# A fused attention and mixture-of-experts layer on eight cores: gating steps among fewer exponentials, the token weights stored from ScalarE, weight loads in another order, the attention output matrix in the y rows' buffer

## The chip, the cores and the metric

The kernel runs on all 8 cores of one Trainium2 chip (trn2), four on each of two dies. Each core works on one sequence of 2048 tokens and reads all weights. The time of a run is device microseconds of the slowest core; a kernel's time is the median over its runs. A trace holds one profiled execution with all eight cores.

## What is computed

The input is layer-normalized, `xn = layernorm(x)`, and the output is `x + attention(xn) + ffn(xn)`, where the second part adds its own `xn`.

- **Attention** has 8 heads and low-rank projections: `c_q = xn @ W_DQ`, `c_kv = xn @ W_DKV` (32 columns each), a shared rotary part of 32, scores scaled by 1/sqrt(160), a softmax over 2048 keys, and an output matrix `W_O` of 1024 by 1024.
- **The mixture of experts** has 8 experts of 1024 to 2048 to 1024 with relu(x wg) * (x wp), then wo. The gates come from router scores over a temperature, three Sinkhorn rounds (subtract the log-sum-exp over the experts, then over the tokens), an exponential and a normalization; the two largest gates of each token are kept:

```
for _ in range(3):
    log_alpha = log_alpha - logsumexp(log_alpha, axis=-1)
    log_alpha = log_alpha - logsumexp(log_alpha, axis=-2)
gates = exp(log_alpha); gates = gates / (sum(gates, axis=-1) + 1e-8)
topk_vals, topk_idx = top_k(gates, 2)
```

The Sinkhorn sum over tokens is over one core's own sequence, so the cores don't talk to each other.

## The kernel before, in words

Everything is written by hand: each engine has its own instruction list, and semaphores order them.

**Stages.** First 16 tiles of 128 tokens are loaded, normalized, transposed and projected. SP stores for each tile the first part of the y rows (line 344) and the bf16 rows `xn_rows` (line 345). Then comes the attention stage: one unit is 4 heads by 512 queries, with 16 key tiles; the loop runs over unit 0 and the first `K1` = 8 key tiles of unit 1. Each key tile has two score products (lines 690, 692), two exponentials on ScalarE (line 1492) and the value products (line 704). Scores and gating use three PSUM slots of two banks in turn: whoever comes next takes the slot used longest ago (`plan`, `take`). After that come the 8 experts. Expert 0 also works off the other key tiles of unit 1, one with each of its first hidden tiles `ft`, and experts 1 to 6 a whole unit each.

**Gating** lies between the exponentials. `GPOS` gives the place of each step within a round, `GLEN` the number of exponentials in a round; `gate_steps(n)` says what follows exponential n on every engine. A1 is an exponential on ScalarE and a row sum on VectorE, A2 a logarithm, a subtraction and a maximum; P1 to P3 are small TensorE products, each behind three filler products; A3 is an exponential, A4 a logarithm; A5 the closing exponential (line 1513), after which VectorE picks the two largest gates (`top2`) and makes the token weights `wr` (line 1196). RK counts the ranks on TensorE, LS builds each expert's list of tokens (line 1179).

**The rows of an expert.** SP stores `wr` behind the `xn_rows` (line 350), and GpSimd gathers up to 544 rows of an expert, with their weights, by its list (`gather_x`, line 434, five gathers each). TensorE transposes them (`x_tile`, line 802), VectorE copies them to SBUF (line 1312). For each `ft` there are 16 up products (line 812); after 16 of them come the down products (`down`, line 845; `down_rest`, line 860). Their results are weighted and added to the rows of y, which GpSimd gathered (`gather_y`, line 446), by VectorE (line 1229), and scattered back (`scatter_y`, line 457). Between the down products stand the transposes of the next expert's rows: after the first, tiles 0 and 1 (`XAT`).

**Weights.** One expert has 12 loads (`load_w`, lines 413 and 423) of 1 MB in SBUF, converted from float32 by GpSimd's DMA queue: 0 to 3 and 4 to 7 are the two halves of the up weights, 8 to 11 the down weights. The ring has 12 slots; load i goes to slot i. In the first stage slots 4 to 9 hold the input tiles (`xin`), until their y stores have landed (`yi`). The attention output matrix `WO` (2 MB) is loaded into slots 8 and 9 (line 500) and used by `out_weights` (lines 732, 736) after `ft` 7, 8 and 9 of expert 0 (`WFT`), in three products.

**GpSimd's order before.** Loads 0 and 1 go between the normalizations, 2 and 3 follow as 0 and 1 land, 4 and 5 when load 2 and all y stores have landed. Then two small steps of the lists, a wait for the stores of `xn_rows`, for `wr` and the lists, the five gathers of expert 0, `WO`, loads 6, 7, 10 and 11. During expert 0: the gathers of expert 1's rows at `ft` 1 to 5, loads 0 to 3 of expert 1 at `ft` 8, loads 8 and 9 of expert 0 once `out_weights` is through, and the y gathers at `ft` 10 to 14:

```
if e == 0 and ft == 9:
    g.wait_ge(m["t_wp"], 3)
    load_w(0, 8)
    load_w(0, 9)
    g.wait_ge(m["v_ls"], 3)
```

The buffer `yg` (128 by 4096 float32, 16 KB a partition) holds the y rows of an expert; before the first gather it holds small weights (`pre`) and a part of the lists (`obh`).

Of the kernel before, what the change touches and what calls it, by code (L numbers as in the profile page):

```python
# [9 lines left out]
BF16 = mybir.dt.bfloat16  # L10
F16 = mybir.dt.float16
I32 = mybir.dt.int32
# [4 lines left out]
D = 1024  # L17
# [14 lines left out]
NW = 12  # L32
# [5 lines left out]
BF = ml_dtypes.bfloat16  # L38

XSLOTS = 12  # L40
SEM_NAMES = (["qc", "qk", "qwo", "qc2", "xw", "xs", "yi", "wt", "sc", "as"]
             + ["x%d" % i for i in range(XSLOTS)]
             + ["al%d" % i for i in range(4)] + ["yg%d" % i for i in range(5)]
             + ["w%d" % i for i in range(NW)]
# [8 lines left out]
                "r_vu", "r_tn", "r_vn", "r_ty", "r_g", "r_pr", "r_vc", "r_vy", "r_y"])  # L53


GPOS = {"A1": 0, "A2": 1, "P1": 2, "P2": 3, "A3": 4, "P3": 5, "A4": 6}
GLEN = 7
A5POS = 3 * GLEN
RKPOS = A5POS + 10
LSPOS = RKPOS + 6  # L60


def gate_steps(n):
    out = []
    if n < 3 * GLEN:
        for nm, o in GPOS.items():
            if n % GLEN == o:
                out.append((nm, n // GLEN))
    if n == A5POS:
        out.append(("A5", 0))  # L70
    if n == RKPOS:
        out.append(("RK", 0))
    if n == LSPOS:
        out.append(("LS", 0))
    return out
# [12 lines left out]


UNIT_OF = {_e: _e + 1 for _e in range(7)}  # L90
K1 = 8

JORD = (0, 4, 1, 2, 3)
XAT = ((0, 1), (), (2, 3), (4,), ())

GFT = ((1, 2, 3, 4, 5), (10, 11, 12, 13, 14))

WFT = (7, 8, 9)

YFT = (5, 6)  # L100

# [21 lines left out]
def plan():  # L123

    where, before, last, order = {}, {}, {}, [0, 1, 2, 3]

    def use(u, allowed):
        k = [x for x in order if x in allowed][0]
        order.remove(k)
        order.append(k)  # L130
        where[u], before[u], last[k] = k, last.get(k), u

    use(("Q", 0), (0, 1, 2))
    for n in range(16 + K1):
        if n % 16 == 0:
            use(("U", n // 16), (3,))
        for n2 in (2 * n, 2 * n + 1):
            use(("S", n2), (0, 1, 2))
            for nm, it in gate_steps(n2):
                if nm[0] == "P" or nm in ("RK", "LS"):  # L140
                    use((nm, it), (0, 1, 2))
        if n == 8:
            use(("Q", 1), (0, 1, 2))
    for j in range(5):
        use(("X", 0, j), (0, 1, 2))
    for e in range(E):
        u = UNIT_OF.get(e)
        kts = key_tiles(e)
        if u is not None and e >= 1:
            use(("U", u), (3,))  # L150
        for ft in range(16):

            g, p = ("G", e, ft), ("P", e, ft)
            use(p, (0, 1, 2))
            where[g], before[g] = where[p], before[p]
            if before[p] is not None and before[p][0] == "P":
                before[g] = ("G",) + before[p][1:]
            if ft < len(kts):
                for p in range(2):
                    use(("S", 32 * u + 2 * kts[ft] + p), (0, 1, 2))  # L160
            if ft % 8 == 7:
                use(("R", e, ft // 8), (0, 1, 2))
            if e == 0 and ft in WFT:
                use(("W", WFT.index(ft)), (0, 1, 2))
            for i in projected(e, ft):
                use(("Y", i), (0, 1, 2))
        for q in range(5):
            use(("O", e, q), (0, 1, 2))
            if q == 0:
                use(("H", e), (0, 1, 2))  # L170
            if q == 2 and next_unit(e) is not None:
                use(("Q", next_unit(e)), (0, 1, 2))
            if e + 1 < E:
                for j in XAT[q]:
                    use(("X", e + 1, j), (0, 1, 2, 3) if q >= 2 else (0, 1, 2))
    return where, before
# [40 lines left out]
def build_nc(T):  # L217
    NT = T // 128
    NB = T // 512
    WHERE, BEFORE = plan()  # L220
# [14 lines left out]
    with contextlib.ExitStack() as stack:  # L235
# [40 lines left out]
        yg = [S["yg"][:, j, :] for j in range(4)]  # L276
        yg.append(S["moe"][:, 16 * CAP + 5 * RW:16 * CAP + 5 * RW + 2 * D].bitcast(F32))
        rs = S["moe"][0:64, 16 * CAP:16 * CAP + 2 * D].bitcast(F32)
        WO = ring[:, 8:10, :].rearrange("p a (c d) -> p (a c) d", d=D)
        xin = ring[:, 4:10, :].rearrange("p a b -> p (a b)").bitcast(F32).rearrange("p (s d) -> p s d", s=XSLOTS)  # L280
        xbk = [S["xT"][:, :, 0:512], S["Eb"].rearrange("p a b -> p (a b)")[:, 0:4096].rearrange(
            "p (c t) -> p c t", c=8)]
# [1 line left out]
        wuqe, wuke, wuve, rw8 = pre[0:33, 0:1024], pre[0:33, 1024:2048], pre[0:33, 2048:3072], pre[0:8, 3072:4096]  # L284
        wuqT = pre[:, 4096:4096 + 8 * 34].rearrange("p (h c) -> p h c", h=8)
        wukT = pre[:, 4400:4400 + 272].rearrange("p (h c) -> p h c", h=8)
        wuvT = pre[:, 4672:4672 + 272].rearrange("p (h c) -> p h c", h=8)
        lav = S["la"].rearrange("p (i e) -> p i e", e=8)
        gexv = S["gex"].rearrange("p (i e) -> p i e", e=8)
        laT = S["la"].rearrange("p (i e) -> p e i", e=8)  # L290
# [39 lines left out]
        def _(q):  # L330
# [10 lines left out]
            for i in range(NT):  # L341

                q.wait_ge(m["p_r"], i + 1)
                q.dma_start(out=dy[i * 128:(i + 1) * 128, :], in_=xin[:, i % XSLOTS, :]).then_inc(m["yi"], 16)
                q.dma_start(out=dxn[i * 128:(i + 1) * 128, 0:D // 2], in_=xn[:, i, :].bitcast(I32)).then_inc(m["xw"], 16)
                if i + XSLOTS < NT:
                    q.wait_ge(m["yi"], 16 * (i + 1))
                    load_x(i + XSLOTS)
            q.wait_ge(m["v_wt"], 3)
            q.dma_start(out=dxn.rearrange("(i p) w -> p i w", p=128)[:, :, D // 2:],  # L350
                        in_=S["wr"].bitcast(I32).rearrange("p (i w) -> p i w", i=NT)).then_inc(m["wt"], 16)
            for b in range(NB):

                q.wait_ge(m["sc"], 80 * (2 * b + 1))
# [3 lines left out]
                for k in range(4):  # L358
                    i = 4 * b + k
                    q.wait_ge(m["v_y"], i + 1)  # L360
                    q.dma_start(out=dy[i * 128:(i + 1) * 128, :], in_=yg[k]).then_inc(m["as"], 16)
            q.wait_ge(m["yi"], 16 * NT)
            q.wait_ge(m["as"], 16 * NT)
            q.wait_ge(m["sc"], 80 * E)

# [30 lines left out]
        def _(g):  # L396
# [77 lines left out]
            load_w(0, 2)  # L474
            g.wait_ge(m["w1"], 16)
            load_w(0, 3)
            g.wait_ge(m["w2"], 16)
            g.wait_ge(m["yi"], 16 * NT)
            load_w(0, 4)
            load_w(0, 5)  # L480


            g.wait_ge(m["t_pj"], NB)
            g.wait_ge(m["v_tk"], 1)
# [12 lines left out]
            g.wait_ge(m["v_ls"], 1)  # L497
            for j in range(5):
                gather_x(0, j)
            g.dma_start(out=WO, in_=dw["wo_attn"].rearrange("(c p) d -> p c d", p=128)).then_inc(m["qwo"], 16)  # L500
            load_w(0, 6)
            load_w(0, 7)
            load_w(0, 10)
            load_w(0, 11)
            for e in range(E):
                xft, yft = (GFT[1], GFT[0]) if e in (2, 4, 6) else GFT
                for ft in range(16):
                    if ft == 8 and e + 1 < E:
                        for i in range(4):
                            load_w(e + 1, i)  # L510
                    if e == 0 and ft == 9:
                        g.wait_ge(m["t_wp"], 3)
                        load_w(0, 8)
                        load_w(0, 9)
                        g.wait_ge(m["v_ls"], 3)
                    if ft in xft and e + 1 < E:
                        g.wait_ge(m["t_g"], 16 * e + ft)
# [51 lines left out]
        def _(t):  # L569
# [214 lines left out]
            for n in range(16 + K1):  # L784
                for p in range(2):
# [1 line left out]
                    if n == 0:  # L787
                        keep_busy(3, 7)
                    gating(2 * n + p)
                if n == 8:  # L790
                    q_proj(1)
                if n > 0:
                    values((n - 1) // 16, (n - 1) % 16)
# [186 lines left out]
        def _(v):  # L980
# [313 lines left out]
                        c0 = S["c0"][32 * dh:32 * dh + 1, :]  # L1294
                        v.tensor_tensor(c0, bank(2 * k + dh)[0:1, :], c0, ALU.add).then_inc(m["v_pre"], 1)

            evac_q(0, WHERE[("Q", 0)])
            v.wait_ge(m["v_tm"], 2 * NB)
            d1(0)
            for n2 in range(32 + 2 * K1):  # L1300
                if n2 == 17:
                    evac_q(1, WHERE[("Q", 1)])
                gating(n2)
                if n2 == LSPOS:
                    scatter_lists(WHERE[("LS", 0)])
                    finish_unit(0)

            def evac_rows(e, j):
# [137 lines left out]
        def _(s):  # L1446
# [48 lines left out]
            def gating(n2):  # L1495
                for nm, it in gate_steps(n2):
# [14 lines left out]
                    if nm == "A5":  # L1511
                        s.wait_ge(m["v_g"], 30)
                        s.activation(out=S["gex"], in_=S["la"], func=AF.Exp).then_inc(m["s_g"], 1)

            for n2 in range(32 + 2 * K1):
                exp(n2)
                gating(n2)
                if n2 == 33:
                    s.wait_ge(m["t_pv"], 16)
                    s.activation(out=S["ucp"], in_=bank(6), func=AF.Copy).then_inc(m["s_uz"], 1)  # L1520
# [102 lines left out]
```

## Time and profile before

| | us |
|---|---|
| median of 3 runs | 1064.38 (1063.21 to 1066.95) |
| profiled execution, its own time | 1063.66 |
| its span, slowest core (6) | 1062.1 |
| fastest core (7) | 1052.0 |
| TensorE busy (core 6) | 989.9, 93% |
| VectorE, ScalarE, GpSimd busy | 349.1, 381.4, 220.0 |
| DMA: GpSimd's queue, share of 16 engines' span | 75.7% |
| DMA: SP's queue | 11.0% |

A span runs from a core's first instruction to its last, and the times in the rows below are counted from the span's start. PE is TensorE, DVE VectorE, ACT ScalarE, POOL GpSimd. An engine's line gives the start, the duration, and in brackets how long the engine had been idle before it and what released it.

### The profile page before, as it was taken

To read this page: it belongs to the slowest core of one execution; us is meant where nothing else is said; L and a number is where in the kernel's file an instruction comes from. 1 tells how busy PE (TensorE), PEld (TensorE's weight loads), DVE (VectorE), ACT (ScalarE), POOL (GpSimd) and SP (SyncE) were. 2 spreads that over 40 slices of the span, in tenths; PEclk is the share of its full clock that TensorE was granted. 3 is DMA by queue.
4 is the path that set the end of the run, shared out by engine and by line. 5 is a ranking of instruction groups with operands and counts; after the bars stand their busy time and mean duration, and the time that the engine had idled before them with its cause. 6 is when DMAs were issued, how large, how long until landed. Compare 5 with 4: busy or idle time off the path is not lost.

```text
span 1062.1 us, 16842 instructions; the slowest of 8 cores (1052.0 to 1062.1 us)
## 1 busy us (share of the span) xinstructions
PE 989.9 (93%) x6283; PEld 410.2 (39%) x6283; DVE 349.1 (33%) x554; ACT 381.4 (36%) x472; POOL 220.0 (21%) x245
## 2 busy tenths in 40 slices
PE   5687769959999999999999999999999999999996
PEld 2332233424333443344333443344334433344442
DVE  5942711306131341125221621143212611162331
ACT  3756835100345215530545035512453055401110
POOL 4320240311311131211211231123021132111111
PEclk8988889979999999999999999999999999999999
DMA  9699799999699879968999979977998899697921
GB/s 266 201 253 242 109 143 178 135 208 171 158 232 168 181 165 189 170 119 174 199 225 198 152 159 191 179 114 171 216 202 182 177 152 196 128 193 171 216 70 64
DMA packets 79159, 186.38 MB, mean 175 GB/s; under 512 B 7615, under 2 KB 7871, under 8 KB 79039
## 3 DMA queue, kind: packets, MB, share of 16 engines
q0 software_dynamic: 65056, 146.72, 75.7%
q1 hardware_dynamic: 14016, 38.50, 11.0%
q8 instruction: 55, 0.90, 0.3%
q14 instruction: 32, 0.26, 0.1%
HBM read 250.44 MB, written 38.86 MB: 272 GB/s over the span
## 4 chain that ended last, share of the span: by engine, by line
PE 84%; DMA 6%; DVE 5%; issue 3%; ACT 0%; POOL 0%; DVEq 0%; SPq 0%; POOLq 0%; ACTq 0%
PE psum L812 41%; PE psum L845 21%; PE psum L690 6%; PE psum L704 5%; DMA s_ring<-wexp 3%; PE psum L822 3%; PE psum L802 2%; DVE s_bst L1022 2%; DMA xn_rows<-s_wr 1%; PE psum L714 1%; PE psum L860 1%; DMA s_ring<-x 1%; DVE s_yg L1229 1%; PE psum L609 1%; PE psum L572 0%
## 5 line engine op out<-in xcount | busy, mean ns | idle before, releaser
L812 PE MATMUL psum<-s_xT,s_ring 128*128 128x512 bf16 x2048 | 461.2, 380 | 0.8 <-DVE s_xT L1312 0.8
L1492 ACT ACTIVATE s_Eb<-psum 128x1024 bf16<-128x1024 f32 x256 | 248.3, 1025 | 164.0 <-PE psum L692 164.0
L812 PEld LDWEIGHTS psum<-s_xT,s_ring 128*128 128x128 bf16 x2048 | 191.7, 98 | 260.3 <-issue 43.0
L845 PE MATMUL psum<-s_ring,s_moe 128*128 128x512 bf16 x1024 | 231.6, 384 | 12.3 <-DMA s_ring<-wexp 12.3
L1358 DVE TENSOR_TENSOR s_moe<-s_rl,psum 128x512 bf16<-128x512 bf16 x128 | 88.0, 688 | 436.5 <-PE psum L812 436.5
L1532 ACT ACTIVATE s_rl<-psum 128x512 bf16<-128x512 f32 x128 | 76.4, 597 | 337.8 <-PE psum L812 337.7
L845 PEld LDWEIGHTS psum<-s_ring,s_moe 128*128 128x128 bf16 x1024 | 98.2, 99 | 134.9 <-issue 24.1
L690 PE MATMUL psum<-s_qt,s_P 64*128 64x512 bf16 x256 | 81.7, 391 | 1.8 <-ACT s_cs L1510 1.0
L692 PE MATMUL psum<-s_qt,s_kk 64*128 64x512 bf16 x256 | 81.9, 392 | 0.0
L413 POOL DMA_DIRECT2D s_ring<-wg x32 | 25.4, 798 | 249.8 <-PE psum L822 223.2
L457 POOL DMA_INDIRECT y<-s_yg,s_lsts x32 | 31.6, 989 | 207.1 <-DVE s_yg L1229 207.1
L1229 DVE SCALAR_TENSOR_TENSOR s_yg<-psum,s_wl,s_yg 128x1024 f32<-128x1024 f32 x32 | 41.0, 1282 | 95.8 <-PE psum L845 95.6
L434 POOL DMA_INDIRECT s_moe<-xn_rows,s_lst x40 | 38.5, 962 | 118.0 <-PE psum L812 105.0
L704 PE MATMUL psum<-s_Eb,s_ckt 128*32 128x512 bf16 x512 | 52.7, 402 | 6.1 <-ACT s_Eb L1492 4.7
L446 POOL DMA_INDIRECT s_yg<-y,s_lst x32 | 30.7, 961 | 125.1 <-PE psum L812 84.0
L704 PE MATMUL psum<-s_Eb,s_cb 128*32 128x512 bf16 x512 | 51.4, 391 | 0.0
L1546 ACT ACTIVATE s_moe<-psum 64x1024 f32<-64x1024 f32 x8 | 8.2, 1021 | 101.9 <-PE psum L860 101.9
L690 PEld LDWEIGHTS psum<-s_qt,s_P 64*128 64x128 bf16 x256 | 15.6, 94 | 62.3 <-issue 61.9
L802 PE MATMUL psum<-s_cb,s_moe 128*128 128x128 bf16 (+1 forms) x320 | 26.9, 234 | 9.9 <-DMA s_moe<-xn_rows,s_lst 5.8
L572 PE MATMUL psum<-s_un 128*128 128x512 bf16 x113 | 34.1, 433 | 2.1 <-POOL s_un L397 1.8
L704 PEld LDWEIGHTS psum<-s_Eb,s_ckt 128*32 128x32 bf16 x512 | 13.5, 93 | 58.3 <-issue 58.2
L802 PEld LDWEIGHTS psum<-s_cb,s_moe 128*128 128x128 bf16 (+1 forms) x320 | 23.6, 152 | 19.8 <-issue 19.4
(187 smaller groups left out, 591.6 us busy)
## 6 DMA issues: line engine op xcount, KB each, us to landing
s_ring<-wg POOLq DMA_DIRECT2D x32, 1024.0 KB, 17.8
s_ring<-wp POOLq DMA_DIRECT2D x32, 1024.0 KB, 27.4
s_ring<-wexp POOLq DMA_DIRECT2D x32, 1024.0 KB, 26.2
s_ring<-x SPq DMA_DIRECT2D x16, 512.0 KB, 14.3
y<-s_ring SPq DMA_DIRECT2D x16, 512.0 KB, 17.3
s_yg<-y SPq DMA_DIRECT2D x16, 512.0 KB, 14.2
y<-s_yg SPq DMA_DIRECT2D x16, 512.0 KB, 9.2
xn_rows<-s_moe SPq DMA_DIRECT2D x16, 256.0 KB, 18.6
```

The costliest lines, as they stand in the source:

```text
L434: g.indirect_dma_start(out=xsb[0:r, j, :].bitcast(I32), out_offset=None, in_=dxn, in_offset=off).then_inc(m["xs"], 16)
L572: t.matmul(bank(b), warm[:, 0:128], warm[:, 128:640], start=True, stop=True)
L690: t.matmul(bank(2 * k), S["P96"][0:64, kt * 128:(kt + 1) * 128], S["qt"][0:64, u % 2, p, :], start=True, stop=True)
L692: t.matmul(bank(2 * k + 1), S["kk2"][64:128, kt * 128:(kt + 1) * 128], S["qt"][64:128, u % 2, p, :], start=True, stop=True).then_inc(m["t_ ...
L704: mm = t.matmul(pb[32 * j:32 * j + 32, b * 512:(b + 1) * 512], w, S["Eb"][:, (2 * n + j // 2) % 4, (j % 2) * 512:(j % 2 + 1) * 512], start ...
L802: mm = t.transpose(bankb(2 * k)[:, c * 128:c * 128 + r], xsb[0:r, j, c:D:8], S["eyeb"][0:r, 0:r])
L812: mm = t.matmul(bank(2 * k + i), wt[:, c % 4, (ft % 8) * 128:(ft % 8 + 1) * 128], S["xT"][:, c, 0:TC], start=(c == 0), stop=(c == 7))
L845: mm = t.matmul(pb[:, (2 * k + dh) * 512:(2 * k + dh + 1) * 512], hT[:, f, j * 128:(j + 1) * 128], wt[:, f % 4, dh * 512:(dh + 1) * 512], ...
L1229: v.scalar_tensor_tensor(yg[j], ps, S["wl"][:, e % 2, j:j + 1], yg[j], ALU.mult, ALU.add).then_inc(m["v_ea"], 1)
L1358: v.tensor_tensor(hT[:, ft, 0:TC], S["rl"][:, n % 2, :], bank(2 * k + 1), ALU.mult).then_inc(m["v_h"], 1)
L1492: s.activation(out=S["Eb"][:, n2 % 4, :], in_=slot(WHERE[("S", n2)]), func=AF.Exp, scale=SC).then_inc(m["s_ex"], 1)
L1532: s.activation(out=S["rl"][:, n % 2, :], in_=bank(2 * k), func=AF.Relu).then_inc(m["s_relu"], 1)
```

## The change

Gating rounds take 5 exponentials instead of 7, and some steps share a place; the first two steps of the first round go ahead of the first attention exponential. The closing exponential moves from 21 to 13 (`A5POS`), RK from 31 to 23, LS from 37 to 31 (it is now 8 behind RK, it was 6). The stage has 6 key tiles of unit 1 instead of 8, so 44 exponentials instead of 48, and expert 0 takes 10 key tiles instead of 8. The second query projection moves from key tile 8 to 15, its copy behind the lists. VectorE's first gating step goes ahead of the copy of the first queries.

The store of `wr` moves from SP to ScalarE, after exponential 24. GpSimd issues nothing between load 3 and expert 0's gathers, and waits for the y stores only behind them; then it issues loads 4 to 7, `WO`, 8 to 11 in one row. `WO` lies in `yg`, so expert 0's y gathers move to `ft` 11 to 15, behind `out_weights`, which moves to `ft` 9, 10 and 11. `wuvT` moves out of `yg`; the y stores count on two semaphores.

```diff
-GPOS = {"A1": 0, "A2": 1, "P1": 2, "P2": 3, "A3": 4, "P3": 5, "A4": 6}
-GLEN = 7
-A5POS = 3 * GLEN
+GPOS = {"A1": -1, "A2": 0, "P1": 1, "P2": 2, "A3": 2, "P3": 3, "A4": 3}
+GLEN = 5
+A5POS = 2 * GLEN + GPOS["A4"]
 RKPOS = A5POS + 10
-LSPOS = RKPOS + 6
+LSPOS = RKPOS + 8
...
-    if n < 3 * GLEN:
+    for it in range(3):
         for nm, o in GPOS.items():
-            if n % GLEN == o:
-                out.append((nm, n // GLEN))
+            if it == 0 and nm == "A2":
+                o = GPOS["A1"]
+            if n == it * GLEN + o:
+                out.append((nm, it))
...
-K1 = 8
+K1 = 6
...
-WFT = (7, 8, 9)
+WFT = (9, 10, 11)
...
-        WO = ring[:, 8:10, :].rearrange("p a (c d) -> p (a c) d", d=D)
+        WO = S["yg"].rearrange("p a b -> p (a b)").bitcast(BF16).rearrange("p (c d) -> p c d", d=D)
...
-        wuvT = pre[:, 4672:4672 + 272].rearrange("p (h c) -> p h c", h=8)
+        wuvT = S["un"][:, 1, 1536:1536 + 272].rearrange("p (h c) -> p h c", h=8)
...
-            q.wait_ge(m["v_wt"], 3)
-            q.dma_start(out=dxn.rearrange("(i p) w -> p i w", p=128)[:, :, D // 2:],
-                        in_=S["wr"].bitcast(I32).rearrange("p (i w) -> p i w", i=NT)).then_inc(m["wt"], 16)
...
-            g.wait_ge(m["w2"], 16)
-            g.wait_ge(m["yi"], 16 * NT)
-            load_w(0, 4)
-            load_w(0, 5)
...
             for j in range(5):
                 gather_x(0, j)
+            g.wait_ge(m["yi"], 16 * XSLOTS)
+            g.wait_ge(m["yj"], 16 * (NT - XSLOTS))
+            for i in range(4, 8):
+                load_w(0, i)
             g.dma_start(out=WO, in_=dw["wo_attn"].rearrange("(c p) d -> p c d", p=128)).then_inc(m["qwo"], 16)
-            load_w(0, 6)
-            load_w(0, 7)
-            load_w(0, 10)
-            load_w(0, 11)
+            for i in range(8, NW):
+                load_w(0, i)
             for e in range(E):
                 xft, yft = (GFT[1], GFT[0]) if e in (2, 4, 6) else GFT
+                if e == 0:
+
+                    yft = (11, 12, 13, 14, 15)
...
-                    if e == 0 and ft == 9:
+                    if e == 0 and ft == 11:
                         g.wait_ge(m["t_wp"], 3)
-                        load_w(0, 8)
-                        load_w(0, 9)
                         g.wait_ge(m["v_ls"], 3)
...
-                if n == 8:
+                if n == LSPOS // 2:
                     q_proj(1)
...
-            evac_q(0, WHERE[("Q", 0)])
             v.wait_ge(m["v_tm"], 2 * NB)
             d1(0)
+            evac_q(0, WHERE[("Q", 0)])
+            gating(-1)
             for n2 in range(32 + 2 * K1):
-                if n2 == 17:
-                    evac_q(1, WHERE[("Q", 1)])
                 gating(n2)
                 if n2 == LSPOS:
                     scatter_lists(WHERE[("LS", 0)])
+                    evac_q(1, WHERE[("Q", 1)])
                     finish_unit(0)
...
+            gating(-1)
             for n2 in range(32 + 2 * K1):
                 exp(n2)
                 gating(n2)
+                if n2 == RKPOS + 1:
+
+                    s.wait_ge(m["v_wt"], 3)
+                    s.dma_start(out=dxn.rearrange("(i p) w -> p i w", p=128)[:, :, D // 2:],
+                                in_=S["wr"].bitcast(I32).rearrange("p (i w) -> p i w", i=NT)).then_inc(m["wt"], 16)
```

## Rows read from the trace of the kernel before

**Rows 1.** Spans and mean granted TensorE clock of two cores.

```profile
core 4: 1061.5 us, clock 0.970
...
core 6: 1062.1 us, clock 0.970
```

**Rows 2.** Timeline of TensorE, core 6: start, duration, instruction, idle before.

```profile
142.16 4.20 PE L802 MATMUL psum<-s_cb,s_moe 128*128 128x128 bf16 x40 [5.80 <-DMA s_moe<-xn_rows,s_lst]
...
218.36 1.91 PE L822 MATMUL psum<-s_ring,s_xT 128*32 128x512 bf16 x32
229.31 3.57 PE L845 MATMUL psum<-s_ring,s_moe 128*128 128x512 bf16 x8 [9.04 <-DMA s_ring<-wexp]
236.14 3.57 PE L845 MATMUL psum<-s_ring,s_moe 128*128 128x512 bf16 x8 [3.27 <-DMA s_ring<-wexp]
...
245.87 0.69 PE L802 MATMUL psum<-s_cb,s_moe 128*128 128x128 bf16 x8 [1.19 <-DVE s_yg L1229]
```

**Rows 3.** The chain that ended last, core 6: start, duration, what.

```profile
115.81 15.57 DMA xn_rows<-s_wr
...
160.55 3.56 PE psum L812 x16
165.19 3.56 PE psum L812 x16
```

**Rows 4.** Windows of core 6: busy times, granted clock, DMA share, GB/s.

```profile
150.00:180.00 30.00, 30.00 (x181) 11.02 (x180) 4.81 (x7) 16.75 (x20) 4.70 (x5) 1.00 1.06 159
180.00:190.00 10.00, 10.00 (x93) 4.17 (x95) 2.97 (x4) 4.12 (x6) 3.08 (x4) 1.00 0.56 152
225.00:230.00 5.00, 0.69 (x2) 0.28 (x3) 0.00 (x0) 0.00 (x0) 0.00 (x0) 0.50 1.02 229
```

**Rows 5.** Timeline of GpSimd, core 6.

```profile
112.45 1.49 POOL L413 DMA_DIRECT2D s_ring<-wg  x2 [25.15 <-DMA y<-s_ring]
...
132.28 1.08 POOL L434 DMA_INDIRECT s_moe<-xn_rows,s_lst  x1 [9.99 <-DMA xn_rows<-s_wr]
...
138.33 0.99 POOL L500 DMA_DIRECT2D s_ring<-wo_attn  x1
...
198.15 1.49 POOL L423 DMA_DIRECT2D s_ring<-wexp  x2 [8.98 <-PE psum L736]
199.94 1.02 POOL L446 DMA_INDIRECT s_yg<-y,s_lst  x1 [0.30 <-issue]
```

**Rows 6.** DMA issues, us to landing: core 6 from 199.5, core 7 from 112.5.

```profile
s_yg<-y,s_lst POOLq DMA_INDIRECT x1, 37.2
...
xn_rows<-s_wr SPq DMA_DIRECT2D x1, 64.0 KB, 4.4
```

**Rows 7.** Timeline of GpSimd, core 4.

```profile
119.63 1.48 POOL L413 DMA_DIRECT2D s_ring<-wg  x2 [26.07 <-DMA y<-s_ring]
...
134.75 0.99 POOL L500 DMA_DIRECT2D s_ring<-wo_attn  x1
```

**Rows 8.** Timeline of TensorE, core 4.

```profile
236.31 2.41 PE L845 MATMUL psum<-s_ring,s_moe 128*128 128x512 bf16 x8 [2.23 <-DMA s_ring<-wexp]
...
245.24 0.69 PE L802 MATMUL psum<-s_cb,s_moe 128*128 128x128 bf16 x8 [1.19 <-DVE s_yg L1229]
```

**Rows 9.** Timeline of ScalarE, core 6.

```profile
71.69 0.30 ACT L1499 ACTIVATE s_gex<-s_la 128x128 f32<-128x128 f32 x1
...
105.77 0.32 ACT L1513 ACTIVATE s_gex<-s_la 128x128 f32<-128x128 f32 x1
...
126.23 9.38 ACT L1492 ACTIVATE s_Eb<-psum 128x1024 bf16<-128x1024 f32 x10 [2.03 <-PE psum L692]
```

**Rows 10.** Timeline of VectorE, core 6.

```profile
115.44 0.29 DVE L1196 TENSOR_TENSOR s_wr<-s_wr,s_gk 128x128 f32<-128x128 f32 x1
...
124.99 0.20 DVE L1179 TENSOR_SCALAR s_lst<-psum 128x40 int32<-128x40 f32 x1 [2.01 <-PE psum L777]
```

**Rows 11.** Windows of core 4, columns as in rows 4.

```profile
180.00:190.00 10.00, 9.84 (x94) 3.98 (x94) 3.32 (x5) 3.72 (x5) 3.08 (x4) 1.00 0.43 86
```

More of the change, by code:

```diff
@@ L40 @@
 XSLOTS = 12
-SEM_NAMES = (["qc", "qk", "qwo", "qc2", "xw", "xs", "yi", "wt", "sc", "as"]
+SEM_NAMES = (["qc", "qk", "qwo", "qc2", "xw", "xs", "yi", "yj", "wt", "sc", "as"]
              + ["x%d" % i for i in range(XSLOTS)]
@@ L343, in _ @@
                 q.wait_ge(m["p_r"], i + 1)
-                q.dma_start(out=dy[i * 128:(i + 1) * 128, :], in_=xin[:, i % XSLOTS, :]).then_inc(m["yi"], 16)
+                q.dma_start(out=dy[i * 128:(i + 1) * 128, :], in_=xin[:, i % XSLOTS, :]
+                            ).then_inc(m["yi" if i < XSLOTS else "yj"], 16)
                 q.dma_start(out=dxn[i * 128:(i + 1) * 128, 0:D // 2], in_=xn[:, i, :].bitcast(I32)).then_inc(m["xw"], 16)
@@ L361, in _ @@
                     q.dma_start(out=dy[i * 128:(i + 1) * 128, :], in_=yg[k]).then_inc(m["as"], 16)
-            q.wait_ge(m["yi"], 16 * NT)
+            q.wait_ge(m["yi"], 16 * XSLOTS)
+            q.wait_ge(m["yj"], 16 * (NT - XSLOTS))
             q.wait_ge(m["as"], 16 * NT)
@@ L789, in _ @@
                     gating(2 * n + p)
-                if n == 8:
+                if n == LSPOS // 2:
                     q_proj(1)
```

## The prediction

> **What bounds the kernel now.** I read the spans of the cores first [rows 1]: core 6 sets the time with 1062.1 us, core 4 is 0.6 us behind, so the forecast must hold for both. The profiled execution took 1063.66 us, 1.6 more than its span, and the median of the runs is 0.7 above that. A prediction for the median is therefore the slowest span plus 2.3.
>
> Then I read TensorE's timeline around the end of expert 0 [rows 2]. The up products end at 220.2 (218.36 + 1.91). The first down product should follow at once. Instead its first eight matmuls start at 229.31 and the next eight at 236.14, both released by a transfer of down weights: 9.0 and 3.3 us of waiting. Sixteen matmuls at full clock take 3.56 us [rows 3]; here eight take 3.57 each time, because the granted clock has fallen to 0.50, the 1.2 GHz level [rows 4]. The stall costs 12.3 + 2 x 1.8 = 15.9 us. An earlier one stands at 142.16, where the transposes of expert 0's rows wait 5.8 us for their gather.
>
> The GpSimd timeline tells why the weights are late [rows 5]. The output matrix lies in ring slots 8 and 9, and the two loads into these slots are issued at 198.15, when it has been used. They queue behind everything issued since the matrix's own load at 138.33. The DMA engines are full in between (share 1.06, 159 GB/s) but for one gap at 180 to 190 [rows 4]. Its order holds: the first y gather, issued after those two loads, lands 37.2 us after issue at 237.1, 1.0 after the second of them [rows 2, 6]. So this stretch is bound by the load queue: 12 MB of weights from 138.33 to 236.14, 97.8 us. On core 4 it is 134.75 to 236.31, 101.6 us [rows 7, 8].
>
> What starts the queue is the gather of expert 0's rows at 132.28 [rows 5], and its last releaser on core 6 is the store of the token weights: issued at 115.81, it takes 15.57 us [rows 3], because two weight loads were issued at 112.45 [rows 5]. On core 7 the same store took 4.4 us [rows 6].
>
> **The change, part by part.**
>
> *Gating among fewer exponentials.* A gating round began at 71.69, and the closing exponential after three rounds came at 105.77 [rows 9]: 34.1 us with 21 exponentials between, 11.4 a round. Two exponentials of 0.94 us fewer (ten in 9.38 us [rows 9]) give 9.5 a round; the upper bound is the old 11.4. Every step still waits for the one before; the lower bound is 7 us, an estimate: 3 of the 11.4 are attention work ahead of the next step on ScalarE or TensorE. I take 8.5, nearer the row less its exponentials, from a start 2 us earlier (the first exponential of gating goes ahead of attention's): 69.7 + 25.5, so 95.2, with bounds 91 and 104. From there the lists took 19.2 us (124.99 [rows 10]). There are now 18 exponentials in place of 16, but the two copies of the finished unit come later, so I take 20.6: lists at 115.8.
>
> *Token weights stored from ScalarE.* The weights were ready 10 us after the closing exponential (115.44 + 0.29 [rows 10]), so now at 105.2. ScalarE reaches its new wait after exponential 24, at about 108 (eleven at 0.94 and some 2 us for the ranks), so nothing is held up behind it; were the weights later, the exponentials behind it would wait as long. SP loses an issue with nothing behind it before the first scatter. The landing is bounded by 4.4 us [rows 6] and 15.57 [rows 3]. I take 5.5, near core 7's, because no weight load is in the queues then: 113.5. The Trainium skill speaks against this part: the page "DMA: Bandwidth & Descriptors", section "Issuing engines are not separate DMA queues", says that transfers from ScalarE, SyncE and GpSimd run on the same 16 engines, and that another issuer saves issue time only. By it the queue buys nothing and the time is the third rival's, 1063; by rows 6 what counts is the absence of loads, and it is the forecast's. The two loads of 112.45 are in fact moved.
>
> *Loads in another order.* Loads 4 and 5 move behind the gather, with the wait for the y stores. GpSimd no longer waits for those before its list work. The gather still needs the rows' own stores, which SP issues in turn with the y stores: they end at 112.5 on core 6 and 119.6 on core 4 [rows 5, 7]. So the first gather is at 116.8 on core 6 (the lists, then 1.0) and at 121 on core 4 (the stores, with 1.4 for the last one and the start). The five gathers take 6.05 us (132.28 to 138.33). The first load is then issued at 122.9 on core 6 and 127.1 on core 4.
>
> *Output matrix in the y buffer.* Loads 8 to 11 follow the matrix at once, so the wait of 15.9 us goes. All weights of expert 0 are in time: at 6.6 us a load (1.05 MB at 159 GB/s [rows 4]) load 7 lands near 155, needed at about 174; the matrix near 170, needed at 184; load 11 near 200, needed at 216. **What is late next** is the gather of y rows, which now uses that buffer after its third product. It is issued at 196 to 208, in program order behind loads 0 to 3 of expert 1 (issued at about 174). These wait for 14 MB instead of 12, since loads 4 and 5 no longer go ahead, but the gap closes. Against a share of 1.06 it cost 10 x (1.06 - 0.56)/1.06 = 4.7 us on core 6 and, at 0.43, 5.9 on core 4 [rows 4, 11]. So fourteen loads take 97.8 + 13.2 - 4.7 = 106.3 us on core 6 and 101.6 + 13.2 - 5.9 = 108.9 on core 4. They end at 229.2 and 236.0. The y rows land 1.0 later and the addition takes 1.5 to its reader. That reader is the second transpose of expert 1, which needs the PSUM slot that the addition frees and already waits for it in rows 2. It starts at 231.7 and 238.5; before it started at 245.87 [rows 2] and 245.24 [rows 8]. TensorE reaches it near 221, idles 10 to 18 us, and restarts at the lower clock: by rows 2, eight matmuls lose 1.8 us, and I take 2.5 (0 to 5). Everything after it is as before.
>
> *Six key tiles in place of eight, the second query projection, list step and copy of queries later.* Each key tile moved into expert 0 costs TensorE 4.64 - 3.56 = 1.1 us [rows 3], 2.2 in all; four exponentials leave the stage before. The copy of the second queries behind the lists adds about 3 us of waiting on ScalarE, the first copy behind two reductions 0.8. All of it lies ahead of the wait for the y rows and is covered by it; without that cover it would count in full. The moved weight transposes, the split semaphore and the later place of the weight products move no work between engines: nothing.
>
> *Sum.* Core 6: 1062.1 - 14.2 + 2.5 = 1050.4. Core 4: 1061.5 - 6.7 + 2.5 = 1057.3. The core whose stores end last sets the time: 1057.3 + 2.3 = 1059.6; its stores may end somewhat earlier with no other core's loads 4 and 5 beside them, so 1059. With the bounds (clock 0 to 5, load rate 6.2 to 6.9 us, stores 3 us either way) this case reaches from 1051 to 1065.
>
> **Rivals.**
>
> 1. *The y rows come in time and TensorE bounds the stage.* The attention stage ends at 131 (lists 115.8, copy and scores 2.4, twelve exponentials 11.3, two copies and the values 1.5) instead of 142.16: -11.2, +2.2 for the key tiles, -15.9 for the stall, 24.9 in all, 1040. For it: y rows move faster than weights (229 GB/s while they come in [rows 4]). Against it: the full DMA engines [rows 4]. Chance 0.13.
>
> 2. *Slower: the queue does not give back its gap.* If the fourteen loads run at the mean of the whole stretch on core 4, 101.6/12 = 8.5 us each, they take 118.5 us, the reader starts at 248.1, and with 2.5 for the clock the span is 1066.9: 1069. It decides from 8.1 us a load. For it: that is the only pace measured end to end. Against it: the share of 0.43 in the gap [rows 11]. Chance 0.15.
>
> 3. *The store is late all the same.* Landing 15.57 us after 108, it puts the first gather at 124.5 and the first load at 130.5 on both cores; core 4 then gains 0.8, 1063. For it: rows 3; against it: rows 6. Chance 0.17.
>
> The forecast has 0.55.
>
> **From these to the numbers.** A measurement of this kernel can tell 0.3% from no change, 3.2 us: 1061.2 to 1067.6. Of the forecast's 0.55, 0.38 lies below, 0.14 within, 0.03 above. The first rival is faster. The second is slower with 0.12 and within with 0.03; the third within with 0.13, slower with 0.03, faster with 0.01. Sum: 0.52 faster, 0.30 same, 0.18 slower. The range 1046 to 1068 leaves out the first rival and most of the second.
>
> **What would show it.** Right: no wait of the down product for down weights; VectorE's first addition of expert 0 waits 10 to 18 us for the y gather, and the second transpose of expert 1 waits for that; DMA share near 1.05 without a gap from 130 to 230; closing exponential near 95, first load at 123 to 127. Wrong: the addition waits for TensorE (first rival); loads over 8 us apart (second); the first gather released by the token weights' store after 120 (third). If the gating rounds stay above 10 us, the first gather is late on every core.

## The result, and the profile after

The change takes 1059.31 us (median of 5 runs, 1057.41 to 1060.97) against 1066.28 for the kernel before, run beside it (5 runs, 1063.21 to 1066.95). The ratio is 0.9949, with a 95% interval of 0.9935 to 0.9963: 0.5% faster. The forecast was 1059.0. Where some runs of a kernel were slow, with one die at a lower clock, its median still counts them and the ratio does not.

The profiled execution took 1057.41 us. Core 6 is again the slowest, and the others now stand as much as 15 us below it. Spans of two cores, for [rows 1]:

```profile
core 3: 1040.4 us, clock 0.979
...
core 6: 1055.8 us, clock 0.969
```

The wait for down weights [rows 2] is gone. Groups of instructions of TensorE on core 6 (busy us, mean ns | idle before):

```profile
L845 PE MATMUL psum<-s_ring,s_moe 128*128 128x512 bf16 x1024 | 227.4, 379 | 0.0
...
L802 PE MATMUL psum<-s_cb,s_moe 128*128 128x128 bf16 (+1 forms) x320 | 26.7, 233 | 23.8 <-DVE s_yg L1229 22.4
```

In its place the transposes of the next expert's rows (line 802) wait 22.4 us in all for additions to the y rows. Waits of TensorE on core 6 from 120 to 320 us (total, times, longest) show that 19.5 us of it are a single wait:

```profile
PE psum L802 <- DVE s_yg L1229: 19.5, 1, 19.5
```

VectorE's timeline on core 6 says for which addition, and for what that waits:

```profile
236.22 1.28 DVE L1229 SCALAR_TENSOR_TENSOR s_yg<-psum,s_wl,s_yg 128x1024 f32<-128x1024 f32 x1 [21.50 <-DMA s_yg<-y,s_lst]
```

It is the first addition of expert 0, 21.5 us idle for the y gather. On core 3, the fastest:

```profile
221.08 1.28 DVE L1229 SCALAR_TENSOR_TENSOR s_yg<-psum,s_wl,s_yg 128x1024 f32<-128x1024 f32 x1 [8.95 <-DMA s_yg<-y,s_lst]
```

The start of this addition is nearly the whole difference between the cores. Span less start is 1055.8 - 236.22 = 819.6 on core 6 and 1040.4 - 221.08 = 819.3 on core 3; on the others it is 819.4 to 820.4. Before, core 6 began it at 244.43, and 1062.1 - 244.43 = 817.7 were left (817.5 to 817.7 over the cores):

```profile
244.43 1.28 DVE L1229 SCALAR_TENSOR_TENSOR s_yg<-psum,s_wl,s_yg 128x1024 f32<-128x1024 f32 x1 [3.76 <-PE psum L845]
```

So this one time can stand for the result.

What leads up to it, GpSimd on core 6 [rows 5]: the first gather, the first load behind it, and the first y gather.

```profile
118.95 1.07 POOL L436 DMA_INDIRECT s_moe<-xn_rows,s_lst  x1 [10.91 <-DMA xn_rows<-s_wr]
...
124.99 1.63 POOL L415 DMA_DIRECT2D s_ring<-wg  x2
...
195.59 1.02 POOL L448 DMA_INDIRECT s_yg<-y,s_lst  x1 [18.81 <-PE psum L736]
```

The last of the fourteen loads ahead of this y gather is issued at 176.0. Times to landing of the last four, issued from 173.7 on:

```profile
DMA to landing us min/median/max: 39.0/48.4/58.1
```

So the last lands at 176.0 + 58.1 = 234.1, and the addition follows 2.1 later.

And windows of the same core (us, busy times, then granted clock, DMA share, GB/s), for [rows 4]:

```profile
130.00:180.00 50.00, 49.24 (x312) 19.77 (x311) 9.47 (x17) 23.64 (x29) 9.85 (x12) 0.94 1.07 155
180.00:190.00 10.00, 10.00 (x71) 3.77 (x69) 3.83 (x4) 3.37 (x5) 0.00 (x0) 1.00 1.06 171
190.00:212.00 22.00, 22.00 (x126) 9.28 (x124) 5.49 (x8) 3.10 (x6) 5.76 (x7) 1.00 1.05 183
212.00:237.00 25.00, 6.13 (x38) 3.14 (x35) 1.21 (x2) 0.00 (x0) 2.04 (x3) 0.69 1.05 190
```

The gap at 180 to 190 is closed: the DMA engines are full from 130 to 237. TensorE loses its time in the last row, 6.13 us busy of 25, and the granted clock falls to 0.69.

The gating part, ScalarE on core 6 [rows 9]: the three round starts, the closing exponential (line 1513), the store's issue.

```profile
68.39 0.31 ACT L1499 ACTIVATE s_gex<-s_la 128x128 f32<-128x128 f32 x1 [1.67 <-DVE s_la L1084]
...
77.62 0.30 ACT L1499 ACTIVATE s_gex<-s_la 128x128 f32<-128x128 f32 x1
...
84.97 0.31 ACT L1499 ACTIVATE s_gex<-s_la 128x128 f32<-128x128 f32 x1
...
92.09 0.31 ACT L1513 ACTIVATE s_gex<-s_la 128x128 f32<-128x128 f32 x1 [0.49 <-DVE s_la L1274]
102.99 0.40 ACTq L1522 DMA_DIRECT2D xn_rows<-s_wr  x1
```

Rounds take 9.2, 7.4 and 7.1 us, and the closing exponential comes 13.7 us earlier than at 105.77. The lists [rows 10] are done at 111.5:

```profile
111.27 0.20 DVE L1179 TENSOR_SCALAR s_lst<-psum 128x40 int32<-128x40 f32 x1 [2.54 <-PE psum L777]
```

The store does not land until 15.1 us after its issue, at 118.1, and the gather starts 0.9 later. DMA view of core 6 from 95 to 130 us (40 slices of 0.875 us; then issue, KB, us to landing):

```profile
DMA  9999999999999955544444332000055247998698
...
xn_rows<-s_moe SPq DMA_DIRECT2D x1, 256.0 KB, 20.2
...
xn_rows<-s_wr ACTq DMA_DIRECT2D x1, 64.0 KB, 15.1
```

The other store in this view is the last one of the `xn_rows`, from SP, which the gather needs too:

```profile
97.11 1.95 SPq L349 DMA_DIRECT2D xn_rows<-s_moe  x1
```

It lands at 97.11 + 20.2 = 117.3, so with a punctual store of the weights the gather could have started only 0.7 us earlier.

### The profile page after: what moved, and what is told of

Same layout as the page of the kernel before. It is cut to its first block, busy times and chain, and to the rows that moved or that the text cites. A ratio compares the mean times of both kernels' runs of the same rounds, so it can differ in the third digit from the quotient of the medians.

```text
span 1055.8 us, 16843 instructions; the slowest of 8 cores (1040.4 to 1055.8 us)
## 1 busy us (share of the span) xinstructions
PE 987.3 (94%) x6283; PEld 408.9 (39%) x6283; DVE 348.8 (33%) x554; ACT 382.5 (36%) x472; POOL 219.5 (21%) x245
## 4 chain that ended last, share of the span: by engine, by line
PE 83%; DMA 8%; DVE 4%; issue 2%; ACT 1%; POOL 0%; SPq 0%; DVEq 0%; POOLq 0%; ACTq 0%
PE psum L812 42%; PE psum L845 21%; PE psum L690 6%; PE psum L704 5%; DMA s_yg<-y,s_lst 4%; PE psum L822 3%; PE psum L802 2%; DMA s_ring<-x 2%; PE psum L860 2%; PE psum L714 1%; DMA xn_rows<-s_wr 1%; DVE s_bst L1022 1%; DVE s_yg L1229 1%; DMA y<-s_ring 1%; PE psum L721 0%
## 5 line engine op out<-in xcount | busy, mean ns | idle before, releaser
L845 PE MATMUL psum<-s_ring,s_moe 128*128 128x512 bf16 x1024 | 227.4, 379 | 0.0
L436 POOL DMA_INDIRECT s_moe<-xn_rows,s_lst x40 | 38.5, 962 | 116.8 <-PE psum L812 102.8
L802 PE MATMUL psum<-s_cb,s_moe 128*128 128x128 bf16 (+1 forms) x320 | 26.7, 233 | 23.8 <-DVE s_yg L1229 22.4
## 6 DMA issues: line engine op xcount, KB each, us to landing
s_yg<-y SPq DMA_DIRECT2D x16, 512.0 KB, 14.6
```

Source lines behind the costliest of these rows:

```text
L436: g.indirect_dma_start(out=xsb[0:r, j, :].bitcast(I32), out_offset=None, in_=dxn, in_offset=off).then_inc(m["xs"], 16)
L802: mm = t.transpose(bankb(2 * k)[:, c * 128:c * 128 + r], xsb[0:r, j, c:D:8], S["eyeb"][0:r, 0:r])
L845: mm = t.matmul(pb[:, (2 * k + dh) * 512:(2 * k + dh + 1) * 512], hT[:, f, j * 128:(j + 1) * 128], wt[:, f % 4, dh * 512:(dh + 1) * 512], ...
```

## The experiments

The theory to be tested: what is left is the order of GpSimd's queue (the y rows stand behind fourteen loads), started by the first gather. The rivals: the loads are simply owed, in whatever order; the queue that issues the store matters; the two key tiles or the gating part alone decide.

**The y rows ahead of expert 1's loads.** Against the changed kernel:

```diff
-                    yft = (11, 12, 13, 14, 15)
+                    yft = ()
...
-                    if ft == 8 and e + 1 < E:
+                    if ft == 8 and 0 < e and e + 1 < E:
...
+                        for q in range(5):
+                            gather_y(0, q)
+                        for i in range(4):
+                            load_w(1, i)
```

> The changed kernel with one thing moved: loads 0 to 3 of expert 1 are issued behind expert 0's five y gathers (all five right after the output weights' third product) instead of ahead of them. Theory (the y rows are late because of their place in the load queue): the first addition of expert 0 no longer waits for its gather (below 2 us, was 21.5 on core 6), the second transpose of expert 1 starts near 218 to 221, the loads land by 240, just before expert 1's first product at about 245; time 1040 to 1045. Rival (the queue's total is the bound, whatever the order): the same 15 to 20 us are lost a little later, at expert 1's first up products, which wait for load 0 to 3; time 1056 to 1060.

Measured: 1053.2 us (1049.65, 1052.02, 1054.39 and 1064.80), ratio 0.9902 (0.9871 to 0.9933). VectorE on core 5, its slowest:

```profile
218.52 1.28 DVE L1233 SCALAR_TENSOR_TENSOR s_yg<-psum,s_wl,s_yg 128x1024 f32<-128x1024 f32 x1 [3.18 <-PE psum L849]
```

The addition now waits for TensorE alone, and so it does on all eight cores. But a new wait follows in expert 1. Waits of TensorE and VectorE on core 5 from 200 to 330 us (total, times, longest):

```profile
PE psum L694 <- DVE s_yg L1248: 9.2, 2, 6.4
```

```profile
DVE s_yg L1248 <- DMA s_yg<-y: 14.6, 3, 11.5
```

These are the y rows that SP reloads for the projected rows of a unit, late beside the loads that were put off. So the order made the wait of 9 to 21.5 us, and on the eight cores 4.2 to 9.2 us of it came back as a later one: both the theory and the first rival hold a part.

**The projected rows later too.** In expert 1 at hidden tiles 8 and 9 instead of 5 and 6:

```diff
-    if e % 2 == 0 or ft not in YFT:
+    yft = (8, 9) if e == 1 else YFT
+    if e % 2 == 0 or ft not in yft:
```

> e1_y_first, whose y rows came in time but whose TensorE then waited 9.2 us at expert 1's sixth and seventh hidden tile for VectorE's projection additions, which waited 11.5 us for their y rows; here expert 1's projected rows are taken at hidden tiles 8 and 9 instead of 5 and 6. Theory (the y rows' reload stands in the same DMA queue debt, and 3 tiles of 4.64 us cover it): the wait at the additions falls below 2 us and the time by 8 to 12 us against e1, to 1041 to 1046. Rival (the debt is passed on once more): another wait of 5 us or more appears in expert 1, at the y gathers of its own additions or its down weights; time 1050 to 1055.

Measured: 1053.67, 0.9900 (0.9875 to 0.9925), no gain over the one above. The reload's wait is gone, and the y gather of expert 1 is late instead. Waits of TensorE on core 3, 300 to 420 us:

```profile
PE psum L807 <- DVE s_yg L1234: 14.0, 1, 14.0
```

Waits of VectorE there:

```profile
DVE s_yg L1234 <- DMA s_yg<-y,s_lst: 16.7, 1, 16.7
```

Over the eight cores this new wait of TensorE is 6.7 to 14.6 us. The wait is handed on from reader to reader, as the rival said: not one bad place, but transfers that are owed.

**The store from SP's queue again.** The three lines of the store go back from ScalarE to SP.

> The changed kernel with the store of the token weights back on SP. Theory (what delays it are SP's own row stores ahead of it in the same queue): it begins only when they are through at 112 to 117, lands 3 to 5 us later than from ScalarE, the first gather at 117 to 123 instead of 114 to 120, and the y rows as much later; time 1062 to 1064. Rival (all queues share the engines, so the queue does not matter): the gather within 1 us of the changed kernel's and time 1058 to 1060.

Measured: 1057.74, 0.9926 (0.9897 to 0.9956), not to be told from the change. The store took, on core 5:

```profile
xn_rows<-s_wr SPq DMA_DIRECT2D x1, 64.0 KB, 15.3
```

Over the cores it was issued at 100.0 to 106.5 (102.3 to 106.5 from ScalarE), and it landed 1.2 to 1.5 us after the last of the `xn_rows`, against 0.6 to 0.8 from ScalarE. No effect of the queue on the time can be seen. This is the rule of the Trainium skill cited in the prediction ("DMA: Bandwidth & Descriptors", "Issuing engines are not separate DMA queues"), and here the runs agree with it.

**The gating part alone, and all but the gating part.** The first is the kernel before with the new steps, six key tiles and the moved copies; the second is the changed kernel with these as before.

```diff
-GLEN = 7
-A5POS = 3 * GLEN
+GLEN = 5
+A5POS = 2 * GLEN + GPOS["A4"]
...
-K1 = 8
+K1 = 6
```

> The kernel before with the gating part of the change alone (places of the steps, six key tiles, second query projection and copies); store on SP, loads and output matrix as before. Theory (the load queue from the first gather on is the bound): closing exponential near 93, the first gather at 122 to 127 instead of 132, and the wait for down weights ends as much earlier; time 1057 to 1062, most of the whole change's gain. Rival (the output matrix's place is what counts, gating is hidden): the wait for down weights of expert 0 grows by what gating gains, time 1064 to 1067.

> The changed kernel with the old gating part (seven exponentials a round, eight key tiles); store on ScalarE, loads in the new order and output matrix in the y buffer stay. Theory: the lists come at 125 again, the first gather at 126 to 127, fourteen loads behind it, the y rows land at 240 to 244; time 1063 to 1068, no gain. Rival (the matrix's place and the load order carry the gain): 1057 to 1061.

Measured: gating alone 1060.63, 0.9975 (0.9964 to 0.9985); the rest alone 1063.49, 1.0004 (0.9991 to 1.0017). The first gather on core 6 with the gating alone:

```profile
120.68 1.08 POOL L436 DMA_INDIRECT s_moe<-xn_rows,s_lst  x1 [3.50 <-DVE s_lsts L1188]
```

And with the rest alone, first GpSimd, then VectorE:

```profile
123.64 1.08 POOL L434 DMA_INDIRECT s_moe<-xn_rows,s_lst  x1 [3.66 <-DVE s_lsts L1184]
```

```profile
237.94 1.28 DVE L1227 SCALAR_TENSOR_TENSOR s_yg<-psum,s_wl,s_yg 128x1024 f32<-128x1024 f32 x1 [21.50 <-DMA s_yg<-y,s_lst]
```

Either half starts this core's gather some 8 to 12 us before 132.28 [rows 5], and the store is no longer its last releaser on any core of either. But which core is late changes between runs, so the latest gather of each run says more: 132.28 before, 124.52 with the gating alone, 128.38 with the rest alone, 119.67 with both. Gating alone keeps 0.25%. The rest alone gains nothing that can be measured: it takes the wait for down weights away and puts fourteen loads instead of twelve ahead of the y rows. Together no down product waits and the gather is earliest: the gating part starts the queue earlier, which pays for the two loads more that now stand ahead of the y rows.

The run with the rest alone also tells why the store lands so late in the changed kernel. There the weights are ready later, and the same store, from the same queue, is issued at 115.4 on core 6, when the row stores have landed (112.6):

```profile
115.36 0.39 ACTq L1519 DMA_DIRECT2D xn_rows<-s_wr  x1
...
xn_rows<-s_wr ACTq DMA_DIRECT2D x1, 64.0 KB, 3.0
```

It takes 3.0 to 3.2 us on the seven cores where the row stores had landed or lacked under 0.3 us, and 4.5 on core 5, where they still lacked 3.2. So what made the early store long was the row stores beside it.

**Eight key tiles in the attention stage**, the changed kernel with `K1 = 8`:

> The changed kernel with eight key tiles of the second unit in the attention stage again instead of six. Theory (their place is covered by the wait for the y rows): the attention stage ends 3 to 4 us later, expert 0 has 2.2 us less on TensorE, the first addition of expert 0 still waits for its gather (15 to 20 us on the late cores) and the time is 1057 to 1061, as changed. Rival (the end of the attention stage sets the time): 1060.5 to 1063.

Measured: 1056.04, 0.9929 (0.9904 to 0.9953), as the change. The addition on core 5, the slowest, still waits:

```profile
233.00 1.28 DVE L1229 SCALAR_TENSOR_TENSOR s_yg<-psum,s_wl,s_yg 128x1024 f32<-128x1024 f32 x1 [19.33 <-DMA s_yg<-y,s_lst]
```

TensorE's work ahead of that wait is covered.

**One load in the idle time before the gathers.** The DMA engines stand still from about 117 to 120 us (the zeros in the DMA row above), so load 10 was issued behind load 3:

```diff
+            load_w(0, 10)
...
-            for i in range(8, NW):
+            for i in (8, 9, 11):
```

> The changed kernel with load 10 of expert 0 issued behind load 3, ahead of the gathers (its slot is free from the start); everything else as changed. Theory (between the last row stores and the first load's data the DMA engines are idle, and the y rows wait for fourteen loads): thirteen loads behind the gather, 6.6 us less; the row stores end 0 to 4 us later beside the load; the y rows land 2 to 6 us earlier and the time is 1053 to 1058. Rival (the load takes from the row stores what it saves later): stores and gather 6 us later, time 1059 to 1062.

Measured: 1056.74, 0.9934 (0.9909 to 0.9959): no difference from the change that can be measured. Waits of TensorE on core 4, 120 to 320 us:

```profile
PE psum L803 <- DVE s_yg L1230: 11.4, 1, 11.4
...
PE psum L803 <- DMA s_moe<-xn_rows,s_lst: 8.8, 1, 8.8
```

The load slows the stores beside it: that of the weights takes 13.9 to 22.7 us, the first gather starts at 120.1 to 126.1 instead of 113.7 to 119.7, and the transposes of expert 0 wait up to 8.8 us for their rows. What it saves at one end it costs at the other. The time lies in the theory's range, but the delay of 6 us is the rival's. All three edits together (rows first, projected rows later, load 10 early):

> e8_y_first_late_proj and e6_load10_early together. Theory: no wait for y rows, additions or weights in experts 0 and 1 on any core; the load ahead of the gather may delay it by up to 4 us on the late cores, which now counts in full, while the debt is one load smaller; time 1040 to 1047. Rival (debt passed on): as e8's, 1048 to 1055.

Measured: 1058.31, 0.9954 (0.9933 to 0.9975), worse than without load 10; on core 5 the transposes wait 4.6 us for the gather and 14.9 for expert 1's first addition.

**The debt spread over expert 1.** The y rows first, as above, and in expert 1 the down loads 8 to 11 only at hidden tile 6, and expert 2's loads 0 to 3 behind expert 1's y gathers:

```diff
+                    if e == 1 and ft == 6:
+                        for i in range(8, NW):
+                            load_w(1, i)
...
+                    if e == 1 and ft == 15:
+                        for i in range(4):
+                            load_w(2, i)
...
-                if e + 1 < E:
+                if 0 < e and e + 1 < E:
```

> e1_y_first with expert 1's transfers put in the order of need too: its down weights (loads 8 to 11) are issued at its hidden tile 6, behind the reload of the y rows, and loads 0 to 3 of expert 2 behind expert 1's own y gathers. Bytes are the same. Theory (each wait was a transfer that stood behind loads needed later, not a lack of bandwidth): no wait of 5 us or more on TensorE between the first transposes and the end on any core; from the second transpose of expert 1 near 218 the rest takes 816 us as before; slowest span 1036 to 1042, time 1039 to 1046. Rival (the sixteen engines lack the time, and the debt is passed on whatever the order): a wait of 5 us or more in expert 1 or 2, time 1050 to 1056.

> e10_debt_spread with eight key tiles in the attention stage instead of six. Theory (the key tiles' place was covered only by the wait for the y rows): without that wait the attention stage's end counts, 3 to 4 us later, less 2.2 us of TensorE time in expert 0: 1 to 2 us slower than e10. Rival (the gather of expert 0's rows sets the start of its transposes): 2 us faster than e10.

> The changed kernel once more, unaltered, on the same chip as the two above, for comparison: 1056 to 1060, with the wait of 9 to 22 us for the y gather in expert 0.

Measured on one chip: 1051.01, 0.9861 (0.9793 to 0.9928) for the spread order, the same with `K1 = 8` (1051.17, 0.9874, 0.9815 to 0.9934), and 1056.4, 0.9929 (0.9893 to 0.9965) for the change repeated. Five of the six runs of the spread order took 1046.75 to 1053.04 (the sixth 1070.23), above the theory's 1039 to 1046 and in part in the rival's 1050 to 1056. Whether the key tiles matter without their cover, the first two cannot tell. No core waits for the y gather at the first addition of expert 0. What stays is the reload in expert 1 (nothing to 7.6 us over the cores), on core 1, 200 to 330 us:

```profile
PE psum L700 <- DVE s_yg L1254: 7.6, 2, 4.5
```

And the DMA engines are not full any more ahead of the y gathers. Windows of core 6:

```profile
180.00:190.00 10.00, 9.84 (x57) 3.81 (x57) 2.62 (x4) 1.19 (x2) 0.00 (x0) 1.00 0.71 174
190.00:212.00 22.00, 21.89 (x127) 9.85 (x129) 5.21 (x8) 2.98 (x5) 10.71 (x13) 1.00 0.88 174
```

From 190 to 212 the share is 0.78 to 0.93 on all eight cores, and it was 0.64 to 0.94 with the y rows first alone. The change itself has 1.05 to 1.08 there. With all four loads behind the y gathers the engines are partly idle until those are issued; the next run asks whether that lost time is what is owed later.

**One load ahead of the y gathers**, to fill that gap:

```diff
+                    if e == 0 and ft == 8:
+                        load_w(1, 0)
...
-                        for i in range(4):
+                        for i in range(1, 4):
                             load_w(1, i)
```

> The kernel of e10_debt_spread with load 0 of expert 1 issued at hidden tile 8 of expert 0, ahead of the y gathers, loads 1 to 3 behind them. In e10 the DMA share falls to 0.71 and 0.88 at 180 to 190 and 190 to 212 on core 6, which is (10 x 0.37 + 22 x 0.20)/1.08 = 7.5 us of transfer time lost, about one load. Theory (what is left in e10 is owed bytes): the gap closes (share at least 1.0 in both stretches), the y rows still land ahead of the first addition (eleven loads of 7.9 us from 125 are 212, the addition comes at 214 to 219), the waits of the projected rows for the additions in expert 1 shrink from up to 7.6 us to under 3, and the median falls by 3 to 6 us, to 1045 to 1048. Rival (the gap is not what the later wait is owed to, or the transfer only changes places): the time stays at 1049 to 1053, with the waits of expert 1 unchanged or a wait of over 2 us back at the first addition.

Measured: 1043.97 (1042.65 to 1044.93, 5 runs), ratio 0.9825 (0.9809 to 0.9841), the fastest version here, faster than both kernels. All its runs lie below all those of the spread order (from 1046.75), though the two ratios' intervals overlap and the two ran on different chips (the kernel before took 1063.1 on the one and 1063.3 on the other). Windows of its slowest core, 3:

```profile
180.00:190.00 10.00, 10.00 (x71) 3.81 (x70) 3.83 (x4) 3.28 (x5) 0.00 (x0) 1.00 1.08 175
190.00:212.00 22.00, 22.00 (x126) 9.30 (x125) 5.26 (x8) 3.44 (x6) 7.72 (x9) 1.00 1.05 227
```

VectorE there, and TensorE's waits on core 1 (120 to 320 us):

```profile
218.23 1.28 DVE L1241 SCALAR_TENSOR_TENSOR s_yg<-psum,s_wl,s_yg 128x1024 f32<-128x1024 f32 x1 [3.18 <-PE psum L857]
```

```profile
PE psum L702 <- DVE s_yg L1256: 6.1, 2, 3.4
```

Core 3 had 1.08 and 0.87 in these two windows with the spread order; now seven cores have 1.03 to 1.06 in the second, and core 4 has 0.98. The gap is closed, no core waits for the y gather at the first addition, and the later wait is gone on five of the eight cores. On three it remains (2.8, 3.1 and 6.1 us), where under 3 was expected, and the time is a little below the 1045 to 1048 of the theory. The rival's 1049 to 1053 is out.

## Why the prediction was right

- **Bound and sum.** Right. After as before, the GpSimd load queue from the first gather sets the end. It was forecast that the gap would close and that fourteen loads would take 106.3 to 108.9 us; on core 6 they took 234.1 - 124.99 = 109.1, or 7.8 us a load, not far from the 8.1 from which the second rival would have decided; over the cores it is 7.1 to 7.8. The y rows came 2.1 us behind, where 1.0 stood. The addition's wait of 10 to 18 us was measured at 9 to 21.5. The restart was put at 2.5 us; what follows the addition took 819.6 - 817.7 = 1.9 longer on core 6, 1.8 to 2.9 over the cores.
- **Gating.** The closing exponential was put at 95.2, with bounds of 91 and 104: it came at 92.1, because rounds two and three ran near the lower bound of 7. That bound does not follow from the figures beside it (11.4 less 3 is 8.4), so it was luck that it held. The lists came at 111.5 where 115.8 stood, so this term was 4.3 us too small a gain.
- **The store.** This is the term that failed. Its landing was taken as 5.5 us, because no load stands in the queues any more; it took 15.1 on core 6 and 9.6 to 15.1 over the cores. With no load about, the row stores were what counted: on every core the store landed 0.6 to 0.8 us after the last of the `xn_rows` (112.0 to 118.1); issued behind these, in the run with the rest alone, it took 3.0. The 4.4 of [rows 6] was read as a duration, but core 7's store was issued at 113.28, and its rows landed at 116.7, 0.9 before it: it was short because it was issued late. For core 6 the rows' own end was taken from before as well, 112.5, and came at 117.3. The store was issued at 103 and not at 108, and landed at 118.1 instead of 113.5. The third rival had the late store, but with the old issue time its gather was at 124.5; it came at 118.95.
- **The errors cancelled.** Early lists and a late store put core 6's gather at 118.95 where 116.8 stood, and the last of all, core 5, at 119.67 where 121 stood for a core with late stores. The spans of the single cores were missed by more: 1050.4 was forecast for core 6 and 1057.3 for core 4, and they took 1055.8 and 1043.0. That 1059.31 lies so near 1059.0 is in part luck; beside the kernel before, the change gained 7.0 us where 5.4 were forecast.
- **Which core.** Core 4 was taken as the late one, from its stores [rows 7]. After, its gather is the second earliest (114.20), and cores 0, 2, 5 and 6 are late. Which cores are late changes from one run to the next; only that some are is constant.
- **Costs put at nothing.** The two key tiles moved into expert 0 cost nothing that can be measured under the wait, as eight key tiles show. That ScalarE's queue buys nothing, which stood as the Trainium skill's reading, is what the runs showed.

## What to carry to other kernels

When a queue works in order and its engines are full, taking one wait away can hand a part of it to the next reader: here 4.2 to 9.2 us of 9 to 21.5 came back. List what stands ahead of every late reader, put the small transfer that is needed first ahead of large ones needed later, and keep just as many large ones in front as the idle time holds: here five gathers moved ahead of three loads, with one left in front and two groups of loads put off in the next expert, took the ratio to before from 0.9949 (0.9929 when repeated) to 0.9825. A part that gains nothing alone (the new order of loads) can still add to another that starts the same queue earlier, so test the parts alone and together. And before a short transfer's time is carried over to another place, see what it ended with: here the store of the weights ended with the row stores beside it, wherever it was issued among them.

## What was not expected of the hardware

- A store of 64 KB that takes 3.0 us when it is issued behind the row stores took 9.6 to 15.1 us beside them, 15.3 on one core from SP's own queue, and while the DMA share had fallen to 0.4 to 0.5 (the row from 95 to 130 us above: 5 and 4 from 107 to 114, 3 and 2 to 117, then 0 until 120). Why the row stores themselves end so late with the engines half idle was not tried, and neither was an earlier place for them.
- The cores of one run differ by 6 us in the start of the first gather (113.7 to 119.7) and by 15 in the y rows (221 to 236). The four cores that start their loads early (119.6 to 121.9) also take less time from there to the addition, 100.8 to 106.3 us, than the four that start at 124.9 to 125.7, 106.8 to 111.2: 221.08 - 120.30 = 100.8 us on core 3, 236.22 - 124.99 = 111.2 on core 6. Why was not tried.
